# Four attention layers of a graph kernel: TensorE adds the masks, two bank pairs hold the broadcast scores, GpSimd makes the third bf16 part

### What is the reference?

```python
for i in range(L):                                   # L = 4
    Q = _ln(h @ Wq[i], gq[i], bq[i])
    K = _ln(h @ Wk[i], gk[i], bk[i])
    qi = Q[src]
    kj = K[dst]
    score = (qi * kj).sum(-1) + 0.1 * (edge_attr * qi[:, :RBF]).sum(-1) + logm[dst]
    smax = jax.ops.segment_max(score, src, num_segments=N)
    es = jnp.exp(jnp.minimum(score - smax[src], 20.0))
    denom = jax.ops.segment_sum(es, src, num_segments=N)
    alpha = es / (denom[src] + 1e-10)
    m = h[dst] @ Wm[i]
    aggi = jax.ops.segment_sum(alpha[:, None] * m, src, num_segments=N)
    z = jnp.concatenate([h, aggi], axis=-1) @ Wu[i]
    z = jnp.where(z > 0, z, 0.01 * z)
    h = _ln(h + z, go[i], bo[i])
```

### Which lines change?

Everything is in `attend`, apart from its constants and `walk`, which now takes lags above 4.

- The mask: ScalarE's step of 128 x 1024 is gone. TensorE writes the mask into PSUM ahead of the broadcast, for each of two banks one matmul of 512 columns with a constant -BIG and one of 512 columns with BIG on the diagonal and the one-hot matrix as the moving operand; the broadcast then accumulates on top.
- VectorE's maximum is a plain `tensor_reduce` over PSUM in place of `tensor_tensor_reduce` with the mask.
- The broadcast scores have two pairs of banks (4, 5 and 6, 7) where they had one; the picked queries have one bank where they had two, and the attention sum has one where it had two.
- The third bf16 part is made by GpSimd, nine strips behind its gather. The second part has a ring of four where it had two.
- TensorE's order, VectorE's order and the lags are new: the adding up runs four strips behind the turn of the scores instead of three.

```diff
-    assert depth <= U
     W = 2 * U if n % U == 0 and (n // U) % 2 else U
-    looped = U + (n - U) // W * W
+    first = U if depth <= U else 2 * U
+    assert depth <= first
+    looped = first + (n - first) // W * W
...
-        junk = main(BT // 2, BF16)
+        spare = main(BT // 2)
+        junk = spare[:, 0:P // 2].bitcast(BF16)
+        all_ones = spare[:, P:P + 256].bitcast(BF16)
+        big_off = spare[:, P + 256:P + 320].bitcast(BF16)
+        big_on = spare[:, P + 320:P + 384].bitcast(BF16)
...
+        x1w, x1wh = edges(hot_n.bitcast(F32), 4, WK), halves(hot_n.bitcast(F32), 4)
...
-        ps_att = [psv[:, b, 0:WK] for b in (3, 7)]
+        ps_att = [psv[:, 1, 0:WK]]
...
+                    if last is not None and 9 <= k:
+                        last(k - 9)
...
+            def thirds(l, k):
+
+                pool.wait_ge(x1_made, (l + 1) * NS + k + 1)
+                if k >= 2:
+                    pool.wait_ge(sc_done, (l + 1) * NS + k - 1)
+                pool.tensor_tensor(x2[:, k % 2], x1w[:, k % 4], x1wh[:, k % 4, :, :, 1], ALU.subtract).then_inc(x2_made, 1)
+
             def layer(l):
                 stage_blocks(l + 1, l * 2 + 2, WL, blk_b, l * 2 + 2)
                 spread_stored(l + 1)
                 pool.wait_ge(table_ready, l * 2 + 3)
-                collect(ed_l, ROWL, at["ph"], l * NS, WK, at["q"], l * NS, lambda k: keys(l, k))
+                collect(ed_l, ROWL, at["ph"], l * NS, WK, at["q"], l * NS, lambda k: keys(l, k), lambda k: thirds(l, k))
...
-                def masks(k, s):
-                    if isinstance(k, int) and k < 4:
-                        hold(act, "act", (ht_loaded[s % 4], landed(l + 1, k, s, 4)))
-                    else:
-                        hold(act, "act", (ht_loaded[s % 4], landed(l + 1, k, s, 4)), (at["gm"], base + k - 3))
-                    act.activation(hn4[:, s % 4, :], hs4[:, s % 4, :], ACT.Identity, bias=neg_big[:, 0:1], scale=BIG).then_inc(at["not"], 1)
...
-                walk(nc, act, NS, [(2, weights), (2, weigh), (1, READ), (0, masks), (1, corrected, True), (0, turn), (1, kept, True)], (ACT_ENGINE, blk_a))
+                walk(nc, act, NS, [(2, weights), (2, weigh), (1, READ), (1, corrected, True), (0, turn), (1, kept, True)], (ACT_ENGINE, blk_a))
...
-                    wait(pe, acc_done, base + k - 1)
+                    wait(pe, acc_done, base + k + 1 - ring)
...
+            def parts_att(i, s, j):
+                return (x0h[:, s % 4], x1wh[:, s % 4], x2h[:, s % 2])[i][:, j, :, 1]
...
-                    again(pe, at["prod"], base, k, 2)
+                    again(pe, at["prod"], base, k, 1)
...
+                def mask_s(k, s):
+                    to = 4 + 2 * (s % 2)
+                    again(pe, at["gm"], base, k, 2)
+                    for h in range(2):
+                        pe.matmul(psv[:, to + h, :], big_off, all_ones, start=True, stop=False, skip_group_check=True)
+                        pe.matmul(psv[:, to + h, :], big_on, hs4[:, s % 4, h * 512:(h + 1) * 512], start=False, stop=False, skip_group_check=True)
+
                 def spread_s(k, s):
                     r = s % 2
                     pe.wait_ge(at["ev"], base + k + 1)
-                    again(pe, at["gm"], base, k, 1)
                     for j in range(C8):
-                        last = pe.matmul(psv[:, 4 + j // 4, (j % 4) * P:(j % 4 + 1) * P], sel[:, j * P:(j + 1) * P],
-                                         s_turn[:, r * P:(r + 1) * P], start=True, stop=True)
+                        last = pe.matmul(psv[:, 4 + 2 * r + j // 4, (j % 4) * P:(j % 4 + 1) * P], sel[:, j * P:(j + 1) * P],
+                                         s_turn[:, r * P:(r + 1) * P], start=False, stop=True, skip_group_check=True)
                     last.then_inc(at["bc"], 1)
...
-                walk(nc, pe, NS, [add_up(l + 1, l + 1, ps_att, parts, 4), (0, pick_query), (1, turn_s), (2, pick_max), (1, spread_s)])
+                walk(nc, pe, NS, [(2, turn_s), (3, pick_max), (2, spread_s), add_up(l + 1, l + 1, ps_att, parts_att, 6), (1, mask_s), (0, pick_query)])
...
+            do(dve.tensor_scalar(big_on, ident[:, :], BIG, None, ALU.mult))
+            do(dve.memset(big_off, 0.0))
+            do(dve.memset(big_off[0:1, :], -BIG))
...
-                    hold(dve, "dve", (at["bc"], base + k + 1), (at["not"], base + k + 1))
-                    dve.tensor_tensor_reduce(out=junk[:, :], in0=ps[:, 4 * 512:6 * 512], in1=hn4[:, s % 4, :],
-                                             scale=1.0, scalar=-BIG, op0=ALU.add, op1=ALU.max, accum_out=gm[:, r:r + 1]).then_inc(at["gm"], 1)
+                    hold(dve, "dve", (at["bc"], base + k + 1))
+                    dve.tensor_reduce(gm[:, r:r + 1], ps[:, (4 + 2 * r) * 512:(6 + 2 * r) * 512], AX.X, ALU.max).then_inc(at["gm"], 1)
...
-                once, twice = lower(hs_no, weighed, there)
-                walk(nc, dve, NS, [(2, shifted), (0, products), (1, READ), (1, peak), (0, reduced), (1, raised, True), (0, middles), (1, low),
-                                   (2, once), (3, READ), (2, twice), (3, add_raised, True)], (DVE_ENGINE, blk_a))
+                    dve.scalar_tensor_tensor(o, o, cor[:, s % 8:s % 8 + 1], ps_att[0], ALU.mult, ALU.add).then_inc(acc_done, 1)
+
+                def once(k, s):
+                    dve.wait_ge(at["ph"], base + k + 1)
+                    wait(dve, sc_done, hs_no * NS + k - 3)
+                    dve.tensor_tensor(x1w[:, s % 4], x0[:, s % 4], x0h[:, s % 4, :, :, 1], ALU.subtract).then_inc(x1_made, 1)
+
+                walk(nc, dve, NS, [(0, products), (1, READ), (1, peak), (0, reduced), (1, raised, True), (0, middles), (1, low), (5, READ),
+                                   (2, once), (5, add_raised, True), (1, shifted)], (DVE_ENGINE, blk_a))
```

More of the change, by code:

```diff
@@ L124, in turn @@
                     f(k - lag, (u - lag) % W)
-    for u in range(U):
+    for u in range(first):
         turn(u, u)
-    with eng.Fori(0, (n - U) // W) as i:
+    with eng.Fori(0, (n - first) // W) as i:
         for u in range(W):
-            turn(i * W + U + u, U + u)
+            turn(i * W + first + u, first + u)
     for u in range(n - looped + depth):
@@ L229, in build @@
         mx = small[:, 0:4]
-        cor = small[:, 4:8]
+        cor = hot_n.bitcast(F32)[:, 4 * ROW:4 * ROW + 8]
         gm = small[:, 32:34]
@@ L250, in build @@
         half_pi = sb("half_pi", [P, 1])
-        neg_big = sb("neg_big", [P, 1])
         blk_of = sb("block_of_partition", [P, 2])
@@ L357, in build @@
         he4j = hot_e.bitcast(F8).rearrange("p (s j c) -> p s j c", s=4, c=P)
-        hn4 = hot_n.rearrange("p (s c) -> p s c", s=4)
         rows8g = edges(arena[:, scratch_at:], 8, WG)
@@ L434, in build @@
         at = {n: sem("att_" + n) for n in (
-            "q", "keys", "not", "prod", "red", "mid", "tr", "ev", "bc", "gm", "max", "low", "cor",
+            "q", "keys", "prod", "red", "mid", "tr", "ev", "bc", "gm", "max", "low", "cor",
             "sub", "exp", "ph")}
@@ L636, in load_edges, with load_node_hots @@
                 return step
-            def load_node_hots(kbp_no, masked=None):
+            def load_node_hots(kbp_no):
                 def step(k, s):
                     hold(sp, "sp", (ht_used, kbp_no * NS + k - 3))
-                    if masked is not None and not (isinstance(k, int) and k < 4):
-                        hold(sp, "sp", (at["not"], masked * NS + k - 3))
                     sp.dma_start(hs4u[:, s % 4, :], hot_na[bass.ds(k * P, P), :]).then_inc(ht_loaded[s % 4], 16)
@@ L679, in layer @@
                 spread(l + 1, row_b)
-                walk(nc, sp, NS, [(0, load_node_hots(l * 2 + 3, l)), (0, load_edges(0, R, at["keys"], l * NS)), (2, load_edge_hots(hot_ea, l + 1))])
+                walk(nc, sp, NS, [(0, load_node_hots(l * 2 + 3)), (0, load_edges(0, R, at["keys"], l * NS)), (2, load_edge_hots(hot_ea, l + 1))])
             with sp.Fori(0, L - 1) as l:
@@ L789, in source_block, with collect @@
                 pool.tensor_copy(st4[:, k % 4, :, 0:w], of[:, :, 0:w]).then_inc(st_made, 1)
-            def collect(tab, w_row, used, base, w, picked, picked_base, more=None):
+            def collect(tab, w_row, used, base, w, picked, picked_base, more=None, last=None):
                 def after(k):
@@ L798, in after @@
                         more(k - 4)
+                    if last is not None and 9 <= k:
+                        last(k - 9)
                 gather(tab, w_row, map_a, used, base, after)
-                for k in range(NS, NS + 4):
+                for k in range(NS, NS + (4 if last is None else 9)):
                     after(k)
@@ L1015, in corrected @@
                     hold(act, "act", (at["max"], base + k + 1))
-                    act.activation(cor[:, s % 4:s % 4 + 1], nneg[:, bass.ds(b, 1)], ACT.Exp, bias=mx3[:, s % 2, 0:1], scale=-1.0).then_inc(at["cor"], 1)
```

(29 more changed lines are left out.)

### What did one profiled run look like?

The page is one execution under the profiler, slowest core; times in us unless marked ns, Lnnn a source line. Parts: engine busy times, 40 slices in busy tenths (PEclk is TensorE's granted clock), DMA queues, the critical chain, the costliest instruction groups (busy, mean ns, idle before and its releaser), DMA issues.

```text
span 13915.3 us, 633523 instructions
## 1 busy us (share of the span) xinstructions
PE 11188.4 (80%) x194575; PEld 9501.6 (68%) x194575; DVE 12082.2 (87%) x29602; ACT 8512.3 (61%) x28744; POOL 7319.2 (53%) x9217
## 2 busy tenths in 40 slices
PE   3799999577667898798898898898996667686576
PEld 3566666357566777687777777787776666676566
DVE  8688888588998899889998899898998889799997
ACT  0466666285776788668886788768885312167630
POOL 3577777363554555365553555355552455465436
PEclk5555555559557655595557755595555678685596
DMA  9433333966995777487774777577776966589857
GB/s 375 138 84 84 84 84 85 51 196 255 285 286 219 238 190 189 115 319 190 189 190 176 259 190 190 137 293 197 192 193 191 296 199 222 166 303 282 234 201 204
DMA packets 3519406, 2772.99 MB, mean 199 GB/s; under 512 B 2341177, under 2 KB 3123128, under 8 KB 3519018
## 3 DMA queue, kind: packets, MB, share of 16 engines
q1 hardware_dynamic: 2793946, 1087.59, 31.1%
q0 software_dynamic: 236192, 860.68, 21.0%
q10 hardware_dynamic: 489008, 821.78, 16.2%
HBM read 1656.63 MB, written 1112.41 MB: 199 GB/s over the span
## 4 chain that ended last, share of the span: by engine, by line
PE 26%; DVE 25%; DMA 14%; issue 14%; ACT 9%; SPq 5%; DVEq 5%; ACTq 1%; POOL 0%; POOLq 0%
DMA chunk_layer_rows<-arena 7%; DVE arena L1895 6%; PE ps L1203 5%; PE ps L1194 5%; ACT arena L1034 4%; DVE arena L1822 3%; DMA arena<-edge_hot_b 3%; PE ps L1327 3%; PE ps L1294 2%; PE ps L1362 2%; PE ps L1186 2%; DVEq L110 2%; DVE arena L1800 2%; DMA chunk_gated<-arena 1%; DVE small L1853 1%
## 5 line engine op out<-in xcount | busy, mean ns | idle before, releaser
L1327 PE MATMUL ps<-arena 128*128 128x49 bf16 x56160 | 2592.8, 213 | 893.0 <-DVE arena L1838 429.2
L1327 PEld LDWEIGHTS ps<-arena 128*128 128x128 fp8e4 x56160 | 2333.4, 115 | 1206.8 <-issue 1193.8
L1294 PE MATMUL ps<-block_tables,arena 128*128 128x98 bf16 (+2 forms) x56160 | 2448.2, 201 | 565.6 <-DVE arena L1808 282.5
L1294 PEld LDWEIGHTS ps<-block_tables,arena 128*128 128x128 bf16 (+1 forms) x56160 | 2216.9, 99 | 797.3 <-issue 424.2
L777 POOL COPY block_tables<-arena 128x294 bf16 (+2 forms) x2340 | 1424.7, 609 | 2191.0 <-PE ps L1294 1327.1
L970 ACT ACTIVATE arena<-ps 128x392 f32<-128x392 f32 (+1 forms) x3900 | 1710.5, 480 | 1027.3 <-PE ps L1294 616.2
L761 POOL DMA_INDIRECT arena<-chunk_layer_rows,map_a x1040 | 1054.6, 1014 | 2049.0 <-ACT arena L1034 1958.5
L1034 ACT ACTIVATE arena<-arena,small 128x49 f32<-128x49 f32 x8320 | 1996.9, 323 | 104.5 <-ACT small L1026 6.0
L738 POOL DMA_INDIRECT edge_records<-arena x1563 | 1686.1, 1079 | 567.7 <-issue 321.4
L1808 DVE TENSOR_SCALAR arena<-arena,iota_row 128x1024 bf16<-128x1024 uint8 x2080 | 1566.4, 753 | 113.6 <-PE ps L1294 55.5
L1895 DVE CUSTOM_DVE_ANT_0 arena<-ps,arena 128x1024 bf16<-128x1024 f32 x1040 | 1273.0, 1224 | 324.4 <-PE ps L1362 223.9
(11 more groups left out here) (332 smaller groups left out, 19985.7 us busy)
## 6 DMA issues: line engine op xcount, KB each, us to landing
chunk_layer_rows<-arena ACTq DMA_DIRECT2D x1040, 392.0 KB, 3.3
arena<-node_hot_a SPq DMA_DIRECT2D x1820, 128.0 KB
arena<-edge_hot_a SPq DMA_DIRECT2D x1560, 128.0 KB
chunk_gated<-arena ACTq DMA_DIRECT2D x520, 324.0 KB, 2.6
arena<-edge_records SPq DMA_DIRECT2D x1040, 160.0 KB
chunk_rows<-arena ACTq DMA_DIRECT2D x780, 196.0 KB, 2.0
arena<-edge_records SPq DMA_DIRECT2D x520, 196.0 KB
arena<-edge_hot_b SPq DMA_DIRECT2D x780, 128.0 KB
```

Source lines behind the costliest of these rows:

```text
L1294: last = pe.matmul(psv[:, 2 * r + j // tpb, (j % tpb) * w:(j % tpb + 1) * w], hot[:, s, j * P:(j + 1) * P], bt4[:, s, i, 0:w], start=i == ...
L1327: last = pe.matmul(to[s % 2], he4j[:, s % 4, j, :], low_part(i, s, j), start=j == 0 and i == 0, stop=j == C8 - 1 and i == 2)
```

### How fast was the old version?

| what | value |
|---|---|
| time, median of three | 13,917.24 us |
| profiled execution, its own time | 13,916.99 us |
| span of its trace | 13,915.3 us |
| VectorE busy (DVE) | 12,082.2 us, 87% |
| TensorE busy (PE) | 11,188.4 us, 80% |
| ScalarE busy (ACT) | 8,512.3 us, 61% |
| GpSimd busy (POOL) | 7,319.2 us, 53% |
| mean granted TensorE clock, whole span | 0.611 of 2.4 GHz |

### Faster or slower?

New time over old: 1.0184, so slower.

The changed kernel takes 14,182.7 us (median of 8 runs, 14,145 to 14,202) against 13,920.3 us before (8 runs). The ratio is 1.0184, 95% interval 1.0172 to 1.0196: slower by 1.8%, and outside the forecast range. The profiled execution has a span of 14,183.4 us.

What follows compares the result with a forecast made beforehand. VectorE was taken to bound attention, TensorE right behind: 3.3 us busy plus old gaps makes 3.7 us, with mutual waiting 3.8 us a strip; 0.58 x 1,040 = 600 us less, 13,310 us, range 13,080 to 13,850 us.

Steps and rivals of the forecast that it cites:

- VectorE's old gaps: VectorE in attention: 0.38 us of gaps a strip, carried over to bring 3.3 us busy to 3.7 us.
- GpSimd is half idle, it fits: GpSimd in attention: it is half idle, so a subtraction of 392 elements, about 1.0 us, fits.
- 3.3 us busy and 0.38 us of gaps: VectorE per attention strip: 4.0 us busy less 0.62 us leaves 3.3 us; with the old gaps 3.7 us.
- The price of the removed work: VectorE in attention: loses the third part, 0.62 us a strip; the maximum stays near 1.22 us.
- the denser stream brings the full clock: TensorE in attention: the denser stream brings the full clock, strip about 3.5 us, below VectorE.
- The row used: TensorE's broadcast in attention: 1,024 columns take 1.03 us at the half clock, 177.4 us over 172 strips.
- The other prices: TensorE in attention: 49-column matmuls 32 ns each at the full clock; strip about 3.5 us there, 5.7 us at half clock.
- The feared other side: TensorE in attention: clock stays at 0.50, strip 5.7 us, about 15,300 us; chance of slower by over 0.2% is 0.21.

### Why was the prediction wrong?

The prediction was 13,310 us, 600 us less than before, from 4.38 to 3.8 us a strip; the kernel took 14,183 us, 4.60 us a strip. Two steps of it failed. That GpSimd takes the third bf16 part at no cost is why the kernel got slower: it accounts for the loss of 262 us against the kernel before. That VectorE's old gaps would stay is the larger part of the forecast gain that never came: with GpSimd's subtraction all but gone and its place mended the kernel still took 13,844 us, 534 us above the forecast; it is called the fastest kernel below.

**The main cause: "GpSimd is half idle, it fits".** The subtraction was sized well (0.86 us against about 1.0 us), and GpSimd had room for it (65% busy). What failed is the step from "has room" to "costs nothing". With the third part given back to VectorE and everything else as in the change, the kernel took 13,915 us (ratio to before 0.9978), so moving this one step to GpSimd is the whole loss. It has two sides:

- *Its place.* The step stood in GpSimd's list behind one that idled 1.3 us a strip for a DMA of edge records. TensorE's adding up waited 0.15 us a strip for it, and the queue that loads the next edge records waited for the adding up (412 us of 800 us). Swapping the two GpSimd steps, with no work changed, gave 14,048 us, 134 us back. With the subtraction cut to one element per partition, the same swap took the kernel from 14,051 to 13,844 us and the idle time ahead of the adding up from 0.25 to 0.05 us a strip. At full size that idle time hardly fell (34 to 29 us in 800 us): the adding up then waited for a VectorE step that stood behind a blocked one, so the two sides are not independent.
- *Its work.* While GpSimd subtracts, VectorE's small steps with two inputs in SBUF stand still until it ends, to within 0.02 us in the timeline. VectorE's three small steps grew by 0.42 us a strip. The turn and the broadcast of the scores on TensorE, and with them the next maximum, wait for what they make. With the two GpSimd steps swapped, cutting the subtraction to one element as well gave 13,844 us, another 204 us.

The Trainium skill has this on the page "SBUF — State Buffer", section "Who interferes with whom": a VectorE instruction with two SBUF inputs contends with a GpSimd instruction that reads SBUF, the later one blocks fully, and one with at most one SBUF input, outside the two-port modes, does not contend. The trace agrees: the raising of the node maximum, which reads two SBUF operands, took more than 0.25 us in 630 of 1,040 strips and in 534 of these ended with the subtraction, while the maximum over PSUM keeps its 1,224 ns throughout.

**VectorE, "3.3 us busy and 0.38 us of gaps".** The price of the removed work was right: the third part takes 0.61 us when VectorE makes it, and the maximum over PSUM without the mask took 1,224 ns as before. But VectorE was busy 764.67 of 900 us, 3.9 us a strip, and idle 0.69 us. Both terms were wrong even without GpSimd's part in it. With the subtraction cut to one element and its place mended, VectorE was busy 739 of 900 us, 3.53 us a strip, and idle 161 us, 0.77 us a strip at 4.30 us. The busy term came out high because its steps overlap each other less: their durations add up to 0.42 us a strip more than the busy time, and to 0.60 us more in the kernel before. The idle time was 0.34 us for a register read behind short steps, 0.22 us ahead of the products, mostly for GpSimd's addition to the keys, and 0.16 us for the maximum picked back by TensorE. Carrying the old gaps over took for granted that the old loop was limited by VectorE's work alone. Of the 0.46 us a strip by which VectorE's busy time fell in that kernel, 0.39 us came back as waits. Moving the register read behind a long step, with GpSimd's subtraction as in the change, removed the gap ahead of that step and no time at all (14,187 us).

Which part of the new order makes these waits was not tried. One candidate shows in every trace: GpSimd waited 23 us of 800 us for edge records before, 233 us in the changed kernel and 311 us in the fastest one, since the queue that loads them now waits for the adding up, which runs two strips later than before with as many places for what is loaded.

**TensorE, "the denser stream brings the full clock".** Half right. The granted clock went from 0.50 to 0.84, and with the mask matmuls left out it was 0.50 again and the kernel took 14,250 us; so the masks brought the clock and paid for themselves. The masks were priced at 1.75 us at the half clock and 0.9 us at the full one. The row used, 1.03 us for 1,024 columns, would give 2.06 us; in the trace of the changed kernel the four mask matmuls start 0.43 us apart at the half clock and 0.21 to 0.22 us at the full one, 1.7 and 0.9 us. The other prices held too (24 narrow matmuls 0.79 us at the full clock; the whole list 3.6 us against 3.5 us forecast, and 5.3 against 5.7 us at the half clock).

But a third of the time stayed at 1.2 GHz, and this is where most of the loss shows. Over the four attention loops, ten strips at each end left out, strips wholly at the full clock took 4.27 us in the mean in the changed kernel (464 of 956), 4.23 us with the third part back on VectorE (571) and 4.11 us in the fastest kernel (613); those that touched the half clock took 4.90, 4.44 and 4.55 us. So GpSimd's step cost 0.04 us a strip at the full clock and 0.46 us in the others, and with it fewer strips lay at the full clock. Whether the lower clock lengthens a strip or a delayed strip lowers the clock, these means can't tell, and no run held the clock. They do show that the full clock alone would not have given the 3.8 us forecast: the fastest kernel took 4.11 us there. The feared other side, 15,300 us at 0.50, did not come.

### What carries over to other kernels?

An idle engine is not a free engine. Before a step is moved to GpSimd, ask which VectorE steps with two SBUF inputs will run beside it, whether those are on the chain, and which slow wait stands ahead of the step in GpSimd's in-order list; put the step ahead of a DMA wait that it does not need. And when work is taken off the engine that bounds a loop, do not carry the old gaps over: trace the round trips to the other engines, since they can become the limit once the work is gone.

### What did the runs show of the hardware?

- A VectorE step on one element per partition took 0.75 us, and one on eight 0.84 us, beside a GpSimd subtraction of 392 elements (0.84 us), and 0.15 us otherwise. Both read two operands in SBUF.
- TensorE's granted clock stayed at 0.50 over 1,000 us in which it was 90% busy with matmuls of 1, 49 and 128 columns, and rose to 0.84 at 86% busy with four matmuls of 512 columns a strip among them. More work at a higher clock took it hardly longer: 776 of 900 us against 759 of 900 us without them.
- A `tensor_reduce` of 128x1024 from PSUM takes as long (1,224 ns) as the fused add and maximum with a second operand in SBUF, without the 82 ns read of the accumulator behind it.
